# Attention block: masked scores in the probabilities' bank, and queries four units ahead

### What is the reference?

```python
q_pe = _apply_rope(q_pe, cos, sin)
scores = (einsum('bshd,bthd->bhst', q_nope, k_nope) + einsum('bshd,btd->bhst', q_pe, k_pe)) * scale
scores = jnp.where(causal, scores, finfo.min)
probs = jax.nn.softmax(scores, axis=-1)
out = einsum('bhst,bthd->bshd', probs, v).reshape(b, s, NH * V_DIM) @ wo.T
x = x + out * silu(base(xn) + lora(xn))
```

### What does the change do?

The masked scores and the row maximum's pass go from the score bank into the probabilities' bank; the exponential works in place there, and the next scores wait for the maximum (`s_max`) in place of the exponential (`s_exp`). Queries are made four units ahead and not three, with four `q32` buffers for two. GpSimd makes a query's low half between the multiplications and the addition of the next unit's rotation. ScalarE makes the high half a step later, the rope weights are absorbed earlier, and a swap is issued ahead of the unit's last transpose.

```diff
@@ fillers
-    if qt == 2 and UPI * it + s // 4 + 3 < NU:
-        out.append(("q", UPI * it + s // 4 + 3))
-    if uu == 0 and qt == 3 and pair + 1 < NP:
-        out.append(("A", pair + 1))
+    if it == 0 and s == 0:
+        out.append(("q", AHEAD - 1))
+    if qt == 2 and UPI * it + s // 4 + AHEAD < NU:
+        out.append(("q", UPI * it + s // 4 + AHEAD))
+    if it == 0 and s == 1:
+        out.append(("A", 1))
+    if uu == 3 and qt == 1 and pair + 2 < NP:
+        out.append(("A", pair + 2))
...
-        q32 = [sb(f"q32_{i}", [P, S]) for i in range(2)]
+        q32 = [sb(f"q32_{i}", [P, S]) for i in range(4)]
@@ DMA issue: swap, step
+                sp.wait_ge(s_qa, W(it, u - 1, UPI))
...
-                if s % NQ == NQ - 2:
-                    transpose_fourth(UPI * k + s // NQ)
                 for kind, p in fillers(k, s):
                     if kind == "q":
                         swap(k, p)
+                if s % NQ == NQ - 2:
+                    transpose_fourth(UPI * k + s // NQ)
@@ TensorE: scores
-                    pe.wait_ge(s_exp, W(it, n - 1, SPI))
+                    pe.wait_ge(s_max, W(it, n - 1, SPI))
@@ ScalarE: query copy, exps, step
-                    if i >= 2:
-                        act.wait_ge(s_ql, W(it, i - 1, UPI))
+                    if i >= 4:
+                        act.wait_ge(s_ql, W(it, i - 3, UPI))
...
-                if n >= 2:
-                    act.wait_ge(s_pl, W(it, n - 1, SPI))
-                act.activation(pBank[n % 2][:, 0:w], sBank[n % 2][:, 0:w], ACT.Exp, bias=nmax[:, n % 8:n % 8 + 1],
+                act.activation(pBank[n % 2][:, 0:w], pBank[n % 2][:, 0:w], ACT.Exp, bias=nmax[:, n % 8:n % 8 + 1],
...
-                if s % 4 == 3 and UPI * k + s // 4 + 2 < NU:
+                if s % 4 == (3 if k == 0 and s < 8 else 0) and UPI * k + s // 4 + 2 < NU and (k or s not in (0, 4)):
                     high_query(it, UPI * k + s // 4 + 2)
@@ GpSimd: rope
-                pool.wait_ge(s_ql, W(it, u, UPI))
+                if u == AHEAD - 1:
+                    pool.wait_ge(s_ql, u)
...
                 pool.wait_ge(s_qv, W(it, u + 1, UPI))
-                pool.tensor_tensor(q32[i][KL:P, :], q32[i][KL:P, :], qs[i][KL:P, :], ALU.add).then_inc(s_qa, 1)
-                low_query(it, u)
+                if u >= AHEAD:
+                    low_query(it, u - 1)
+                    pool.wait_ge(s_ql, W(it, u, UPI))
+                pool.tensor_tensor(q32[j][KL:P, :], q32[j][KL:P, :], qs[i][KL:P, :], ALU.add).then_inc(s_qa, 1)
+                if u == NU - 1:
+                    low_query(it, u)
@@ VectorE: row_max
-                dve.tensor_tensor_reduce(sBank[n % 2][:, 0:w], sBank[n % 2][:, 0:w], mask[:, S - w:S], -1.0, 3e38,
+                if n >= 2:
+                    dve.wait_ge(s_pl, W(it, n - 1, SPI))
+                dve.tensor_tensor_reduce(pBank[n % 2][:, 0:w], sBank[n % 2][:, 0:w], mask[:, S - w:S], -1.0, 3e38,
                                          ALU.add, ALU.min, nmax[:, n % 8:n % 8 + 1]).then_inc(s_max, 1)
```

More of the change, by code:

```diff
@@ L61 @@
 LAG = 6
+AHEAD = 4
 NPT = 4
@@ L240, in attention_kernel @@
         start_ctx.close()
+        PT = [sb(f"probsT{i}", [P, UB, P], f16) for i in range(2)]
         qh = [sb(f"qh{i}", [P, S], f32r) for i in range(4)]
@@ L246, in attention_kernel @@
         OTh, OTl = sb("OTh", [P, GP, B * S], f32r), sb("OTl", [P, GP, B * S], f32r)
-        Mh, Ml = sb("Mh", [P, GP, D], f32r), sb("Ml", [P, GP, D], f32r)
-        PT = [sb(f"probsT{i}", [P, UB, P], f16) for i in range(NPT)]
+        Mh, Ml = (xTl[:, i, :].rearrange("p (g d) -> p g d", g=GP) for i in range(2))
+        PT += [sb(f"probsT{i}", [P, UB, P], f16) for i in range(2, NPT)]
         block = ctx.enter_context(nc.Block())
@@ L298, in swap @@
                 sp.wait_ge(s_qc, W(it, u + 1, UPI))
-                sp.dma_start(qs[i][KL:P:2, :], q32[i][KL + 1:P:2, :]).then_inc(s_sw[i], 16)
-                sp.dma_start(qs[i][KL + 1:P:2, :], q32[i][KL:P:2, :]).then_inc(s_sw[i], 16)
+                sp.wait_ge(s_qa, W(it, u - 1, UPI))
+                sp.dma_start(qs[i][KL:P:2, :], q32[u % 4][KL + 1:P:2, :]).then_inc(s_sw[i], 16)
+                sp.dma_start(qs[i][KL + 1:P:2, :], q32[u % 4][KL:P:2, :]).then_inc(s_sw[i], 16)
             def transpose_three(u):
@@ L322, in step @@
                         swap(k, p)
-                for kind, p in fillers(k, s - 3) if s >= 3 else ():
+                if s % NQ == NQ - 2:
+                    transpose_fourth(UPI * k + s // NQ)
+                for kind, p in fillers(k, s - 2) if s >= 2 else ():
                     if kind in ("A", "M") and p + 2 < NP:
@@ L637, in high @@
                     act.wait_ge(s_full, W(it, r + 1, RPI))
-                    if i >= 2:
-                        act.wait_ge(s_ql, W(it, i - 1, UPI))
-                    act.activation(q32[i % 2][:, :], src[:, :], ACT.Copy).then_inc(s_qc, 1)
+                    if i >= 4:
+                        act.wait_ge(s_ql, W(it, i - 3, UPI))
+                    act.activation(q32[i % 4][:, :], src[:, :], ACT.Copy).then_inc(s_qc, 1)
                 if kind == "M":
@@ L659, in high_query @@
                     act.wait_ge(s_S, W(it, NQ * (u - 3), SPI))
-                act.activation(qh[u % 4][:, :], q32[u % 2][:, :], ACT.Copy).then_inc(s_qh, 1)
+                act.activation(qh[u % 4][:, :], q32[u % 4][:, :], ACT.Copy).then_inc(s_qh, 1)
             def exps(it, n):
@@ L753, in _ @@
                 step(NI - 1, NI - 1, s)
+                if s == SPI - 2:
+                    act.wait_ge(s_ql, NU)
                 if s >= SPI - 2:
@@ L773, in rope_weights @@
                 pool.wait_ge(s_wrh, W(it, p + 1, GP))
+                if p >= 2:
+                    pool.wait_ge(s_qa, W(it, 4 * p - 1, UPI))
                 raw = WA[p % 2][:, wR:wR + 4 * ROPE].rearrange("p (c h k) -> p c h k", c=2, h=2)
@@ L778, in rope @@
             def rope(it, u):
-                i = u % 2
-                pool.wait_ge(s_ql, W(it, u, UPI))
+                i, j = u % 2, u % 4
+                if u == AHEAD - 1:
+                    pool.wait_ge(s_ql, u)
                 if u % 4 == 3 and u // 4 + 1 < NP:
@@ L785, in rope @@
                 pool.wait_ge(s_sw[i], W(it, 32 * ((u - 3) // 2 + 1), 32 * UPI // 2))
-                pool.tensor_tensor(q32[i][KL:P, :], q32[i][KL:P, :], CQ[KL:P, :], ALU.mult)
+                pool.tensor_tensor(q32[j][KL:P, :], q32[j][KL:P, :], CQ[KL:P, :], ALU.mult)
                 pool.tensor_tensor(qs[i][KL:P, :], qs[i][KL:P, :], SQ[KL:P, :], ALU.mult).then_inc(s_qv, 1)
                 pool.wait_ge(s_qv, W(it, u + 1, UPI))
-                pool.tensor_tensor(q32[i][KL:P, :], q32[i][KL:P, :], qs[i][KL:P, :], ALU.add).then_inc(s_qa, 1)
-                low_query(it, u)
+                if u >= AHEAD:
[4 more added lines that the diff above has]
+                    low_query(it, u)
             def keys(g):
@@ L811, in low_query @@
                 pool.wait_ge(s_qh, W(it, u + 1, UPI))
-                pool.tensor_tensor(ql[u % 4][:, :], q32[u % 2][:, :], qh[u % 4][:, :].bitcast(f32), ALU.subtract)\
+                pool.tensor_tensor(ql[u % 4][:, :], q32[u % 4][:, :], qh[u % 4][:, :].bitcast(f32), ALU.subtract)\
                     .then_inc(s_ql, 1)
@@ L825, in finish_rope @@
                 pool.wait_ge(s_qv, u + 1)
-                pool.tensor_tensor(q32[i][KL:P, :], q32[i][KL:P, :], qs[i][KL:P, :], ALU.add).then_inc(s_qa, 1)
+                pool.tensor_tensor(q32[u][KL:P, :], q32[u][KL:P, :], qs[i][KL:P, :], ALU.add).then_inc(s_qa, 1)
                 pool.wait_ge(s_qa, u + 1)
@@ L852, in _ @@
             finish_rope(2)
+            rope_weights(0, 1)
             low_query(0, 2)
@@ L856, in step @@
                 for kind, i in fillers(k, s):
-                    if kind == "A":
+                    if kind == "A" and i != 1:
                         rope_weights(it, i)
@@ L985, in first_rope @@
                 dve.stream_shuffle(qs[i][KL:P, :], src[KL:P, :], SWAP)
-                dve.tensor_tensor(q32[i][:, :], src[:, :], CQ[:, :], ALU.mult).then_inc(s_qc, 1)
+                dve.tensor_tensor(q32[u][:, :], src[:, :], CQ[:, :], ALU.mult).then_inc(s_qc, 1)
             def drain_base(t):
```

### What did one profiled run look like?

The page is one execution under the profiler, slowest core; times in us unless marked ns, Lnnn a source line. Parts: engine busy times, 40 slices in busy tenths (PEclk is TensorE's granted clock), DMA queues, the critical chain, the costliest instruction groups (busy, mean ns, idle before and its releaser), DMA issues.

```text
span 571.2 us, 12478 instructions
## 1 busy us (share of the span) xinstructions
PE 496.5 (87%) x3984; PEld 378.8 (66%) x3984; DVE 406.7 (71%) x1155; ACT 375.1 (66%) x1050; POOL 369.2 (65%) x317
## 2 busy tenths in 40 slices
PE   4887989988998799979997899799979997898564
PEld 3766767756785578667866776677757775675443
DVE  5987675587777667767776678677767776676666
ACT  3633574578677767787677768776877687766800
POOL 0646477466767776777677866776678567866254
PEclk9999899998999999999999999999999999999778
DMA  8530084289778965686568656975696558767643
GB/s 282 184 116 0 18 151 88 57 186 162 135 111 146 192 142 107 140 194 142 102 135 198 139 98 133 195 146 98 136 196 140 109 110 175 130 112 102 112 147 129
DMA packets 183952, 77.03 MB, mean 135 GB/s; under 512 B 171312, under 2 KB 171952, under 8 KB 183792
## 3 DMA queue, kind: packets, MB, share of 16 engines
q1 hardware_dynamic: 183488, 75.66, 63.8%
q10 hardware_dynamic: 432, 1.00, 0.4%
HBM read 24.60 MB, written 2.10 MB: 47 GB/s over the span
## 4 chain that ended last, share of the span: by engine, by line
PE 41%; DVE 18%; issue 10%; POOL 10%; ACT 7%; DMA 7%; SPq 5%; POOLq 0%; ACTq 0%
PE bank L446 14%; PE bank L499 10%; DMA qs<-q 6%; PE bank L418 5%; PE bank L518 4%; POOL q L789 4%; POOL qs L787 4%; DVE bank L1053 4%; DVE probsHL L1061 4%; PE bank L462 3%; SPq L312 3%; ACT probsHL L681 2%; SPq L299 2%; ACT bank L669 1%; POOL q L786 1%
## 5 line engine op out<-in xcount | busy, mean ns | idle before, releaser
L669 ACT ACTIVATE bank<-bank,nmax 128x128 f32<-128x128 f32 (+3 forms) x256 | 128.7, 503 | 96.5 <-DVE nmax L1053 95.2
L1053 DVE CUSTOM_DVE_ANT_0 bank<-bank,mask 128x128 f32<-128x128 f32 (+3 forms) x256 | 126.3, 493 | 72.5 <-PE bank L499 71.1
L1061 DVE SCALAR_TENSOR_TENSOR probsHL<-bank,probsHL 128x128 f16<-128x128 f32 (+3 forms) x256 | 124.5, 486 | 39.0 <-ACT probsHL L681 38.0
L812 POOL TENSOR_TENSOR ql<-q,qh 128x512 fp32r<-128x512 f32 x64 | 82.0, 1282 | 70.8 <-ACT qh L660 70.7
L499 PE MATMUL bank<-kTh,qh 128*128 128x128 f32 (+3 forms) x256 | 101.8, 398 | 29.5 <-ACT bank L669 15.2
L786 POOL TENSOR_TENSOR q<-q,CQ 64x512 f32<-64x512 f32 x61 | 78.2, 1282 | 64.7 <-DMA qs<-q 61.8
L681 ACT ACTIVATE probsHL<-bank 128x128 f16<-128x128 f32 (+3 forms) x256 | 111.5, 436 | 4.1
L518 PEld LDWEIGHTS bank<-ch,probsT 128*128 128x128 f16 x1280 | 73.3, 98 | 58.0 <-issue 57.1
L518 PE MATMUL bank<-ch,probsT 128*128 128x64 f16 x1280 | 98.9, 195 | 0.0
L499 PE MATMUL bank<-kTl,qh 128*128 128x128 f32 (+3 forms) x256 | 82.6, 323 | 0.0
L499 PE MATMUL bank<-kTh,ql 128*128 128x128 f32 (+3 forms) x256 | 82.5, 322 | 0.0
(11 more groups left out here) (131 smaller groups left out, 915.1 us busy)
## 6 DMA issues: line engine op xcount, KB each, us to landing
Wbuf<-in_wp SPq DMA_DIRECT2D x16, 576.0 KB, 4.3
qs<-q SPq DMA_DIRECT2D x122, 64.0 KB, 2.1
Wbuf<-in_wp SPq DMA_DIRECT2D x16, 448.0 KB, 3.8
xin<-in_x SPq DMA_DIRECT2D x8, 256.0 KB, 5.2
probsT<-probsHL SPq DMA_TRANSPOSE x128, 3.7
Wbuf<-in_x SPq DMA_DIRECT2D x1, 2048.0 KB, 10.1
out<-acc SPq DMA_DIRECT2D x8, 256.0 KB, 2.0
Wbuf<-in_wb SPq DMA_DIRECT2D x1, 1024.0 KB, 8.7
```

The lines of the kernel that those rows point to most:

```text
L669: act.activation(pBank[n % 2][:, 0:w], sBank[n % 2][:, 0:w], ACT.Exp, bias=nmax[:, n % 8:n % 8 + 1], scale=-1.0, accum_out=sums[:, (u // 2 ...
L812: pool.tensor_tensor(ql[u % 4][:, :], q32[u % 2][:, :], qh[u % 4][:, :].bitcast(f32), ALU.subtract)\
L1053: dve.tensor_tensor_reduce(sBank[n % 2][:, 0:w], sBank[n % 2][:, 0:w], mask[:, S - w:S], -1.0, 3e38, ALU.add, ALU.min, nmax[:, n % 8:n % 8 ...
L1061: dve.scalar_tensor_tensor(out=PQ[u % 2][:, o + w:o + 2 * w], in0=pBank[n % 2][:, 0:w], scalar=PS, in1=PQ[u % 2][:, o:o + w], op0=ALU.mult ...
```

### How long did it take before?

| | us |
|---|---|
| median of 3 runs (lowest, highest) | 576.72 (575.33, 578.41) |
| profiled execution, its own time | 572.99 |
| its span | 571.2 |
| TensorE matmul busy | 496.5 (87%) |
| VectorE busy | 406.7 (71%) |
| ScalarE busy | 375.1 (66%) |
| GpSimd busy | 369.2 (65%) |
| TensorE busy in 250 to 300 / 350 to 400 us | 47.99 / 45.38 of 50 |
| granted TensorE clock, whole span | 0.975 of full speed |

### What was predicted before the run?

TensorE's in-order matmuls bound the kernel, so only its idle time can be won: 13 us from the low-half wait and 9 from the score bank, 576.7 - 22 = 555 us, with 546 to 567 us in 8 of 10 cases.

### Did it help?

The edit cost 1.1% of the run time.

The changed kernel takes 581.67 us (median of 8 runs, 577.45 to 584.68) against 576.61 us before (8 runs): ratio 1.0108, 95% interval 1.0075 to 1.0141. Ratios here are taken over runs in the faster of two states that the chip shows, and are not the quotient of the two medians. It is slower, and the prediction of 555 us and its range are missed.

The account below looks back on a forecast made before the run.

Parts of the forecast that it names:

- its idle time to be what can be won: TensorE, busy about nine tenths of each 50 us: a change can win only its idle time, mostly waits before the first score matmul.
- 13 of 14.1 us of TensorE's wait for it go: First score matmul: queries started a unit earlier have GpSimd's low half ready several us early, saving 13 of 14.1 us.
- the sum: TensorE's two waits before scores, 29.3 us: 13 us go for the low half and 9 for the bank, 576.7 - 22 = 555.
- 9 of 15.2 us go: First score matmul: the score bank is free after VectorE's masked minimum, not ScalarE's exponential, saving 9 of 15.2 us.
- VectorE's wait for its own low half mostly hidden: VectorE, one added wait for its own preceding operation in each of 256 steps, mostly hidden behind idle time before the minimum.
- The prediction's own way to slower: VectorE's wait for its own write costs about 0.07 us in all 256 steps, 18 us: 595 us; slower given 0.07.

### Why was the prediction wrong?

The main cause of the slowdown is the order of two DMAs. The change issues the loads of weights two steps behind their use and not three, so that once in 32 steps a 448 KB load goes ahead of the swap of a query's rotary rows. GpSimd makes the low half of the preceding query only after it has the swap and has multiplied, TensorE stands 1.1 to 2.8 us for it, seven times, and its matmuls then run partly at 1.2 GHz (granted clock 0.54 and 0.60 in the 8 us behind one such stall). With the merge weights' loads one step later, so that the swap goes first again, and all else of the change kept, the kernel took 564.98 and, measured again, 563.72 us, against 581.67 us, 1.8% and 1.7% faster than the kernel before. The same loads one step earlier in the old kernel took it from 573.47 to 602.09 us.

A second, smaller cause is the move of the masked scores into the probabilities' bank. Taken back alone, with the load still ahead of the swap, it brought the kernel to 574.83 us, no slower than before (ratio 1.0016, 0.9985 to 1.0046). With the loads a step later it makes no difference clear of noise (561.75 us without it, 563.72 us with it).

Point by point:

- The prediction took TensorE to be the bound and its idle time to be what can be won. The first half held. The second left out that a stall also changes how fast the matmuls behind it go. After the change idle time was the same (75.1 us for 74.7) and busy time 9.8 us longer for the same matmuls; that is the 10.2 us of the span. With eight discarded matmuls in the gap, 56 in all, the clock at that place stayed at 1.00 and the time fell to 572.65 us.
- It said that the low half of a query would be done several us before the scores need it, so that 13 of 14.1 us of TensorE's wait for it go. This is the step that failed. The wait stayed at 14.0 us, in fewer and longer pieces. The argument gave the swap the time that it took before, and did not look at what else the changed order of issues puts into the same queue, though the line stood in the full diff: behind the load GpSimd could start 5.1 us after the swap's issue, ahead of it 3.2 us. With only the load moved the wait falls to 2.0 us, so this mechanism works once the swap is on time. It still does not win idle time as the sum had it: TensorE's idle time is 74.1 us there, because the waits for the maximum, for ring banks and for transposed probabilities make up the rest, and the shorter span goes with a busy time of 487.2 us for 496.5.
- It said that the next scores wait for the row maximum in place of the exponential, and that 9 of 15.2 us go. This failed too, by its size. The wait was renamed: 10.2 us for the maximum, and 13.5 us with the load moved, where the low half no longer hides it. The masked scores in the probabilities' bank alone, on the kernel before, took 578.45 us, ratio 1.0064, slower than before.
- It called VectorE's wait for its own low half mostly hidden and put it at nothing in the sum. That wait alone, with no other edit, gave a ratio of 1.0070 (1.0041 to 1.0100), 4 us. The prediction's own way to slower, 0.07 us in each step, had the price of a step nearly right (0.08 us of idle time), but only some 4 of its 21 us reach the kernel's time: mostly hidden was right, nothing was not. The 4 us are about all that the move to the other bank costs on the kernel before (0.64%).
- What remains open: of the 10.2 us of the span, 4.5 lie ahead of the first merge (119.14 for 114.65 us), and how much of that is work brought forward was not taken apart. Nor was the move to the other bank tried without the wait for VectorE's own write; an exchange inside VectorE's step that halved the wait for the maximum made the kernel slower (571.26 us). And in four whole repeats, at the same granted clock of 1.00, the same matmuls kept TensorE busy 211.16 us with the load moved and 214.31 us before; why is not shown.

### What carries over to other kernels?

When a change moves a filler or a load by a step, write down the new order in each DMA queue: a large load that slips ahead of a small transfer on which another engine waits can cost more than all the waits that the change removes (here some 17 us). Where TensorE is the bound, price a stall by the matmuls behind it as well as by its idle time, and look at the granted clock there first; a moved load or even thrown-away matmuls in the gap are worth a try. A semaphore that makes an engine wait for its own preceding operation in every step is not free, even on an engine that is idle for a quarter of the time (4 us here).

### What did the runs show of the hardware?

- The granted clock fell to its lower level behind short stalls. In the changed kernel TensorE stood 0.82 us and soon after 1.86 us, was busy 2.02 of the 4 us from 316 us, and the clock stood at 0.54 and 0.60 in the next two stretches of 4 us (1.00 is 2.4 GHz, 0.50 is 1.2 GHz). With the load moved it was 1.00 throughout at the same place of the repeat:

```profile
312.00:316.00 4.00, 2.69 (x31) 1.97 (x30) 3.20 (x9) 3.13 (x12) 3.45 (x3) 1.00 1.04 264
316.00:320.00 4.00, 3.38 (x24) 2.36 (x24) 2.88 (x9) 3.57 (x11) 1.50 (x2) 1.00 1.14 228
```

- Over four repeats, with four stalls of 1.5 to 2.8 us, the same matmuls kept TensorE busy 218.14 us, and 211.16 us with the load moved: some 1.7 us for each stall, about as much as the stall itself. Discarded matmuls in the gap kept the clock at 1.00 and made the kernel 9 us faster.
- A swap of 2 x 64 KB behind a load of 448 KB on the same issuing engine let GpSimd start 4.8 to 6.1 us after its issue, and behind 56 KB 2.6 to 3.1 us.
- An engine's wait for its own last write cost 0.08 us of idle time per step (21.4 us in 256 steps), and 4 us of the kernel's time.
